# Layer norm and first projections moved into a prologue, and an even schedule of context halves and filler, in a fused attention and FFN kernel

**Profile.** How to read it: one execution, slowest core, us unless ns; L and a number is a source line. 1 busy time by engine, 2 the same in 40 slices (tenths; PEclk the granted TensorE clock), 3 DMA queues, 4 the chain that set the end, 5 groups by cost and what they waited for, 6 DMA issues and landing times.

```text
span 2421.1 us, 46300 instructions; the slowest of 8 cores (2413.5 to 2421.1 us)
## 1 busy us (share of the span) xinstructions
PE 2245.1 (93%) x16384; PEld 1110.0 (46%) x16384; DVE 1055.5 (44%) x2116; ACT 1193.4 (49%) x1386; POOL 194.9 (8%) x222
## 2 busy tenths in 40 slices
PE   3578899999899989999998999999999999999998
PEld 2244454554455545555433444444444444444444
DVE  3577654665857467475752222121312212221322
ACT  2146789899898979989895101011111101111110
POOL 1323311000000000000000000000101000000000
PEclk8789999999999999999999999999999999999999
DMA  6122113002130222320026547564655646465553
GB/s 160 51 59 66 39 37 66 20 15 51 30 64 10 34 34 41 58 43 6 12 53 171 163 145 212 152 201 148 210 154 160 199 149 209 148 209 152 170 153 105
DMA packets 117019, 251.63 MB, mean 104 GB/s; under 512 B 14656, under 2 KB 25152, under 8 KB 114496
## 3 DMA queue, kind: packets, MB, share of 16 engines
q1 hardware_dynamic: 101088, 181.03, 25.2%
q0 software_dynamic: 15712, 67.65, 12.4%
HBM read 250.72 MB, written 44.04 MB: 122 GB/s over the span
## 4 chain that ended last, share of the span: by engine, by line
PE 77%; DVE 7%; ACT 6%; issue 5%; DMA 2%; POOL 2%; DVEq 0%; SPq 0%; ACTq 0%; POOLq 0%
PE CC L548 15%; PE SS L677 13%; PE FF L548 11%; PE SS L614 8%; PE SS L691 7%; PE FF L691 7%; PE CC L677 6%; PE FF L677 6%; ACT PR L719 6%; PE SS L704 2%; POOL lnx L421 2%; PE CC L704 2%; DMA lnx<-wsc 2%; DVE nrm L775 1%; DVE lnst L861 1%
## 5 line engine op out<-in xcount | busy, mean ns | idle before, releaser
L719 ACT ACTIVATE PR<-SS 128x1024 bf16<-128x1024 f32 (+1 forms) x1088 | 1026.9, 1005 | 201.7 <-PE SS L614 185.0
L548 PE MATMUL CC<-PR,VT 64*128 64x512 bf16 (+3 forms) x4608 | 628.7, 363 | 37.7 <-DVE nrm L775 31.9
L614 PE MATMUL SS<-QK 64*128 64x512 bf16 (+3 forms) x2304 | 425.4, 363 | 56.4 <-ACT PR L719 30.5
L548 PEld LDWEIGHTS CC<-PR,VT 64*128 64x128 bf16 x4608 | 242.1, 94 | 221.5 <-issue 104.4
L677 PE MATMUL SS<-xnT,lnx 128*128 128x512 bf16 x1536 | 339.7, 379 | 2.5 <-DMA lnx<-wsc 2.5
L548 PE MATMUL FF<-xnT,wqk 64*128 64x512 bf16 x2048 | 313.7, 386 | 19.3 <-DVE xnT L803 16.8
L614 PEld LDWEIGHTS SS<-QK 64*128 64x128 bf16 x2304 | 135.1, 94 | 258.7 <-issue 192.4
L677 PEld LDWEIGHTS SS<-xnT,lnx 128*128 128x128 bf16 x1536 | 150.1, 98 | 184.4 <-issue 3.9
L691 PE MATMUL SS<-lnx,QK 128*128 128x512 bf16 x768 | 228.4, 379 | 0.0
L691 PE MATMUL FF<-lnx,QK 128*128 128x512 bf16 x768 | 228.4, 379 | 0.0
L756 ACT ACTIVATE rsc<-FF 128x512 bf16<-128x512 f32 x32 | 17.4, 596 | 374.1 <-PE FF L691 374.1
(11 more groups left out here) (74 smaller groups left out, 1626.2 us busy)
## 6 DMA issues: line engine op xcount, KB each, us to landing
lnx<-wsc SPq DMA_DIRECT2D x576, 256.0 KB, 2.8
wsc<-wf_l POOLq DMA_DIRECT2D x72, 256.0 KB, 4.4
VT<-x POOLq DMA_DIRECT2D x32, 512.0 KB, 10.3
out<-VT POOLq DMA_DIRECT2D x56, 256.0 KB, 3.6
lnx<-x SPq DMA_DIRECT2D x17, 512.0 KB, 4.5
ctx_d<-cbs SPq DMA_DIRECT2D x64, 128.0 KB, 2.4
VT<-x SPq DMA_DIRECT2D x15, 512.0 KB, 4.5
wqk<-ctx_d POOLq DMA_DIRECT2D x4, 1024.0 KB, 14.8
```

The lines of the kernel that those rows point to most:

```text
L548: return pe.matmul(out, w[r], x[r], start=start, stop=stop, skip_group_check=True, tile_position=(64 * h, 0))
L614: mm = pe.matmul(Sl[(s + 1) % 2][:, h * 512 + off:h * 512 + off + w], Ks[g % 2][64 * h:64 * h + 64, j * 128:(j + 1) * 128], q[64 * h:64 * ...
L719: act.activation(P3[s % 8][:, :, 0:w], Sl3[s % 2][:, :, 0:w], AF.Exp, scale=0.125).then_inc(s_exp, 1)
```

**Timings so far.**

| | before |
|---|---|
| device time, median of 3 | 2421.63 us (2420.83 to 2422.38) |
| profiled execution, its own time | 2422.62 us |
| its span (slowest core) | 2421.1 us |
| spans of the 8 cores | 2413.5 to 2421.1 us |
| PE busy | 2245.1 us (93%) |
| ACT busy | 1193.4 us (49%) |
| DVE busy | 1055.5 us (44%) |
| POOL busy | 194.9 us (8%) |

**Reference program.**

```python
# x: (8, 4096, 1024) f32; 16 heads of 64; hidden size 3072; integer weights scaled by 1/127
xn = (x - mean) / sqrt(var + 1e-5)                      # layer norm over 1024
q, k, v = xn @ Wq.T + bq, xn @ Wk.T + bk, xn @ Wv.T + bv
q, k = rope(q), rope(k)
attn = softmax(causal(q @ k.T / 8))                     # per head, 4096 x 4096
s = (attn @ v) @ Wo.T + bo
h = silu(xn @ wg.T) * (xn @ wu.T)
g = silu(h @ wd.T)
out = x + s * g
```

**Patch.** All of layer norm, T and the projections P and V of group 0 (32 items, npre) now run ahead of the first step, on four pairs of PSUM banks in turn (FF, two of scores, one of context). ScalarE normalises every tile, and evicts T and the keys; VectorE takes the statistics, evicts the queries and values and does the rotation (rope). GpSimd normalises nothing. The order of the groups is plain: all of group 0, then all of group 1. Context blocks have two steps each (three at the diagonal), and each half of one is put in a slot of its own, ahead of the filler in that slot. The rest of the filler (56 P and 24 V items) is dealt at a rate that follows from due dates, at most three units per slot on average. There are ten P buffers instead of eight, four V buffers instead of three (the fourth over lnx) and eight query buffers instead of ten. The conversion of the FFN's weights begins at step 20 instead of 150. The FFN's own code is as before.

```diff
-    if it == 0:
-        return [(5, [0, 1, 2])]
-    return ([(5, [0, 1, 2, 3])] + [(i + 3, [i, i + 1]) for i in range(4, 4 * it, 2)]
-            + [(4 * it + 4, [4 * it, 4 * it + 1, 4 * it + 2])])
-
-
-def group_order(nIT):
-
-    f = [(0, 0), (0, 1)] if nIT > 1 else [(0, 0)]
-    for it in range(nIT):
-        if (0, it) not in f:
-            f.append((0, it))
-        if it + 2 < nIT:
-            f.append((1, it))
-    f += [(1, it) for it in range(nIT) if (1, it) not in f]
-    return f + [(g, it) for g in range(2, NG) for it in range(nIT)]
+    return [[i, i + 1] for i in range(0, 4 * it, 2)] + [[4 * it, 4 * it + 1, 4 * it + 2]]
+
+
+VSLOT = (0, 1, 2, 3, 0, 1, 3, 2)
...
+        self.pieces, self.block_steps, self.freed, self.group_end, self.half_last = [], [], {}, {}, set()
+        halves = nblock = 0
         for G, (g, it) in enumerate(self.order):
             blocks = context_blocks(it)
             b = self.first[g, it]
-            for n, (slot, steps) in enumerate(blocks):
+            for n, block in enumerate(blocks):
                 for k in range(2):
-                    self.half_at.setdefault(b + slot + k, []).append(len(self.halves))
-                    self.halves.append(([b + i for i in steps], k ^ (nblock & 1), n == 0 and k == 0,
-                                        n == len(blocks) - 1 and k == 0, k == 0))
+                    for i in block:
+                        self.pieces.append((b + i, k ^ (nblock & 1), halves, n == 0 and k == 0 and i == 0,
+                                            n == len(blocks) - 1, i == block[0], k == 0 and i == block[0]))
+                        self.block_steps.append((b + block[0], b + block[-1]))
+                    self.half_last.add(len(self.pieces) - 1)
+                    halves += 1
+                for i in block:
+                    self.freed[b + i] = halves
...
+        f = [("T", 0, 0, 0), ("T", 0, 0, 1)]
+        for tt in range(nIT):
+            more = [[("T", 0, tt + 1, half)] if tt + 1 < nIT else [] for half in range(2)]
+            f += more[0] + [("P", 0, tt, 0)] + more[1] + [("V", 0, tt, 0)]
+        self.npre = len(f)
+        f += [("P", 1, tt, 0) for tt in range(nIT)] + [("V", 1, tt, 0) for tt in range(nIT)]
+        for g in range(2, NG):
+            f += [("P", g, tt, 0) for tt in range(nIT)]
+            if g in (3, 5):
+                f += [("V", g // 2 + 1, tt, 0) for tt in range(nIT)]
+        due, early = {}, {}
+        for kind, g, tt, _ in f[self.npre:]:
+            if kind == "V":
+                used = [g_old for g_old in range(2 * g) for v in (2 * g, 2 * g + 1) if VSLOT[g_old] == VSLOT[v]]
+                early[kind, g, tt, 0] = max([self.last_step(g_old, nIT - 1) + 7 for g_old in used] + [-1])
+                begin, end = max(early[kind, g, tt, 0], self.first[2 * g - 2, 0]), self.first[2 * g, 0] - 8
+                due[kind, g, tt, 0] = begin + (tt + 1) * (end - begin) // nIT - 20
+            else:
+                due[kind, g, tt, 0] = self.first[g, tt] - 40
+                G = self.pos[g, tt]
+                early[kind, g, tt, 0] = max([self.last_step(g - 2, nIT - 1) + 2 if g > 1 else -1]
+                                            + [self.last_step(*self.order[G - 8]) + 2 if G >= 8 else -1])
+        f[self.npre:] = sorted(f[self.npre:], key=lambda a: due[a])
         self.fill = f
+        self.due, self.early = [due[a] for a in f[self.npre:]], [early[a] for a in f[self.npre:]]
...
+    def _deal(self):
+        n = self.n
+        self.items, self.evict_at, self.fill_done, self.ends_at = {}, {}, {}, {}
+        halves = []
+        for k in range(len(self.pieces)):
+            if k == 0 or k - 1 in self.half_last:
+                halves.append([])
+            halves[-1].append(k)
+        s, h, f, units, pause, credit, gap = -1, 0, 0, 0, 0, 0.0, 0
+        while s + 1 < n or h < len(halves) or f < len(self.due):
+            slot = self.items.setdefault(s, [])
+            for _ in range(2):
+                if h == len(halves):
                     break
-                if done_units == 16:
-                    self.fill_done.setdefault(s, []).append(n)
-                    ended = s
-                    if self.fill[n][0] == "T":
-                        self._tokens(n, s)
-                    n, done_units = n + 1, 0
-            if n == len(self.fill) or early[n] > s:
-                acc = 0.0
-            acc = min(max(acc, -800.0), 2400.0)
-        assert n == len(self.fill), (n, len(self.fill))
-
-    def _vector_jobs(self, nIT):
+                oldest, newest = self.block_steps[halves[h][0]]
+                last = self.pieces[halves[h][0]][4]
+                late = oldest <= s - 8
+                if s < newest + (2 if last else 1) or (gap > s and not late) or (slot and not late):
+                    break
+                slot += ["c"] * len(halves[h])
+                h += 1
+                if h in self.group_end.values():
+                    G = [G for G, e in self.group_end.items() if e == h][0]
+                    self.ends_at.setdefault(s, []).append(G)
+                    gap = s + 3
+            if f < len(self.due):
+                rate = max(((k + 1 - f) * 16 - units) / max(self.due[k] - s - 2 * (k - f), 3)
+                           for k in range(f, len(self.due)))
+                credit = min(credit + min(rate, 3.0), 8.0)
+                while f < len(self.due) and credit >= 1 and len(slot) < 5 and s > pause and self.early[f] <= s:
+                    slot.append("f")
+                    credit -= 1
+                    units += 1
+                    if units == 16:
+                        self.fill_done.setdefault(s, []).append(self.npre + f)
+                        self.evict_at.setdefault(s + 1, []).append(self.npre + f)
+                        f, units, pause = f + 1, 0, s + 2
+            s += 1
+        assert f == len(self.due) and h == len(halves), (f, h)
+        self.last_slot = s
...
-        QK = sb("QK", [128, 10 * 512 + 2 * S], BF16)
+        QK = sb("QK", [128, 8 * 512 + 2 * S], BF16)
         VT = sb("VT", [128, 3 * nJT * 192], BF16)
-        PR = sb("PR", [128, 8 * 1024], BF16)
+        PR = sb("PR", [128, 10 * 1024], BF16)
...
+        Vs = [VT[:, i * nJT * 192:(i + 1) * nJT * 192] for i in range(3)] + [lnx[:, 0:nJT * 192]]
+        P = [PR[:, i * 1024:(i + 1) * 1024] for i in range(10)]
...
+        pre = [FF, SS[:, 0:1024], SS[:, 1024:2048], CC]
+        s_pev = [sem(f"s_pev{i}") for i in range(4)]
...
-                    for r0 in plan.xnorm_at.get(s, []):
-                        if r0 < 8:
-                            continue
-                        pool.wait_ge(s_rstd, r0 // 2 + 1)
-                        for rt in range(r0, r0 + 2):
-                            pool.wait_ge(s_fill, tokens_done(rt - 3))
-                            pool.tensor_scalar(xnb[rt % 3], xl[rt % 6], lnag[:, 2 * rt:2 * rt + 1], lnsc[:, rt:rt + 1],
-                                               ALU.subtract, ALU.mult).then_inc(s_xnp, 1)
...
-                    if s >= 150 and s % 12 == 0 and converted < NWT:
+                    if s >= 20 and s % 12 == 0 and converted < NWT:
...
-                        if n >= 1:
-                            pe.wait_ge(s_fev, 2 * n)
+                        if n < NPRE:
+                            both = pre[n % 4]
+                            if n >= 4:
+                                pe.wait_ge(s_pev[n % 4], 2 * (n // 4))
+                        else:
+                            both = FF
+                            if n > NPRE:
+                                pe.wait_ge(s_fev, 2 * (n - NPRE))
+                        out = [both[:, 0:512], both[:, 512:1024]]
                         rt = 4 * tt + 2 * half
...
+                for _ in range(16 * NPRE):
+                    next(filler)
+                for k in range(4):
+                    pe.wait_ge(s_pev[k], 2 * len(range(k, NPRE, 4)))
+                piece = 0
...
-                    for _ in range(plan.fill_units.get(s, 0)):
-                        next(filler)
-                    for k in plan.half_at.get(s, []):
-                        ps, second, first, last, begins = plan.halves[k]
-                        g, it, _ = plan.steps[ps[0]]
+                    for item in plan.items.get(s, []):
+                        if item == "f":
+                            next(filler)
+                            continue
+                        p, way, half, first, last, begins, new = plan.pieces[piece]
+                        g, it, i = plan.steps[p]
                         G = plan.pos[g, it]
-                        if k > 0 and second != plan.halves[k - 1][1]:
-                            pe.wait_ge(s_ctx, 2 * k)
-                        if begins and not last:
-                            pe.wait_ge(s_exp, ps[-1] + 1)
+                        if begins and not new:
+                            pe.wait_ge(s_ctx, 2 * half)
```

(196 more changed lines are left out.)

161 lines of the change are left out of this document (56 added, 105 removed).

**Outcome.** New time over old: 1.0239, so slower.

| | before | after |
|---|---|---|
| device time, median | 2422.38 us | 2480.37 us |
| ratio, 95% interval | | 1.0239 (1.0221 to 1.0257) |
| profiled execution, its own span | 2421.1 us | 2478.8 us |
| PE busy | 2245.1 us | 2281.8 us (92%) |
| ACT busy | 1193.4 us | 1245.4 us (50%) |

The kernel became 2.4% slower, 58 us. Ratios leave out executions in which one die ran at a lower clock than the other.

A forecast was written before the change was run, and what follows sets the result against it. Up to about 1303 us, the exponential stream and its start were taken as the bound; 125 + 132 + 136 + 857 = 1250 us, plus the FFN's unchanged 1,118, gave 2368 us, between 2335 and 2405 in 8 cases of 10.

The forecast's parts named there:

- the expectation, held at 0.91: Whole kernel: chance 0.91 that it gets faster, against 0.03 for within 0.2% and 0.06 for slower.
- VectorE's work per block: Prologue: statistics, rope and evictions on VectorE take 12 to 13 us per 512 tokens; eight blocks make 100 us.
- The term: Prologue: eight blocks of VectorE work, 100 us, become 125 us with filling and draining the chain.
- a possible limit: Prologue: TensorE may set its length instead of VectorE if the clock stays low; no size given.
- Groups 0 to 5: Attention's other 816 steps: filler per step as before, less waiting, 1.05 us a step, 857 us.
- an even order: Steps with filler: even order removes part of the 0.12 us waiting per step, from 1.07 to 1.05 us.
- The next group: Attention's group before the last: half the usual filler, about 1.00 us a step, 136 us.
- the last: Attention's last group, 136 steps: no filler, 0.97 us a step, 132 us.
- the part behind the last exponential: FFN after attention: stays as it was, 1,118 us.
- The way to the other side: Prologue 165 us at TensorE's 0.71 clock and x loads, middle steps 1.07 or 1.09 us: 2441 us; slower 0.06.

**Why the prediction was wrong.**

The forecast was a gain: 2368 us, between 2335 and 2405. Measured were 2480 us against 2422 before. The direction failed, and with it the expectation, held at 0.91, that the kernel would be faster.

**The main cause: the prologue is a ring of waits, and its length is paid in full.** Each of the 1,088 steps of attention needs an exponential on ScalarE, and none runs during the prologue (the layer norm, transposes and first projections now put ahead of attention). The prologue takes 204.4 us. The kernel before had begun its exponentials at 44.0 us and had done the first two groups at 449.0 us; after the change they were done at 496.1 us, 47 us later, although the 272 steps themselves, now unmixed, took only 291.7 us. For these groups to be done as early as before, the prologue could have lasted 449.0 - 291.7 = 157 us; for the whole kernel, which lost 11 us more behind them, 147. In the prologue no engine was full: between 60 and 120 us TensorE was busy 34.8 us, VectorE 24.8, ScalarE 24.5. A block of 512 tokens took 24.0 us, in which VectorE waits 7.3 us for the projection before it evicts the queries, the shift for ScalarE stands behind that eviction, rope stands behind ScalarE's eviction of the keys, and the next statistics behind rope. With nothing but VectorE's order in the prologue changed (statistics and shifts first, rope a block later) the first exponential came at 146.1 us and the kernel took 2422.8 us, ratio 1.0013 (0.9992 to 1.0034) to the kernel before. So this order is worth 58 us, as much as the slowdown. What was lost behind the first two groups mostly remains in that kernel too: it is 8 us ahead of the kernel before when they are done, at 440.8 us, and gives that back by the end.

**Where the forecast went wrong: a sum of busy times stood for the length of a chain.** It added VectorE's work per block, 12 to 13 us, times eight, and 25 us for filling and draining: 125 us. The work itself was not sized too low: VectorE was busy 86.8 us in the first 200 us. But the loop over the blocks issues each engine's work in one fixed order, and an operation that is ready waits behind one that is not. The ring had to be walked in the diff: which operation stands ahead of `ln_shift(4 * u + 2)` and what it waits for. The Trainium skill says as much of these engines, in "PSUM — Partial Sum Buffer", section "Engine vs sequencer instructions": "ScalarE/VectorE/GpSimdE queues are strict FIFO." The trace agrees: ScalarE idles 6.47 us until a shift of 0.15 us that came right behind the 0.75 us eviction for which VectorE had itself idled 7.32 us. With the shift alone put ahead of that eviction, ScalarE waited 8.5 us for shifts instead of 51.0, and the kernel took 2448.3 us. The term measured 204.4 us instead of 125, which is 79 of the 111 us between 2368 and the span of 2478.8. The order explains 58 of the 79. The other 21 remain in the reordered kernel, where a block takes 14.7 to 16.1 us: TensorE, whose work the forecast named as a possible limit and did not add up, is then the fullest engine (47.5 of 60 us, VectorE 44.0).

**The other terms.** Groups 0 to 5 were put at 1.05 us a step, 857 us, because an even order should take away waiting; they took 879.4 us (groups 0 and 1 took 291.7, groups 2 to 5 587.7), 1.08 a step, 22 us more. The pace in the middle was the old one: 857 exponentials in 920 us against 859. Putting the context halves back in the blocks and slots of before, alone, gave 2473.6 us, 7 us less than the changed kernel, so the new placement removed no waiting. In groups 2 to 6 ScalarE waited 82.8 us for scores, against 65.6 in the kernel before. The next group, put at 136 us, took 140.9; the last, put at 132, took 133.2; the part behind the last exponential, put at 1118, took 1120.8. The errors, 79.4 + 22.4 + 4.9 + 1.2 + 2.8, make up the 111 us.

**The way to the other side** that the forecast named had the right term, a long prologue, and the wrong reason. It blamed the low clock and the loads of x, at 165 us, and gave the kernel 2441 us. Loads were not it: VectorE waited 15 us for x in all, and in the kernel with the reordered VectorE the same loads ran at 152 GB/s against 105 in the same window. The clock does not explain the loss either. It was 0.78 in the changed prologue from 60 to 120 us, and the first half of the projection P took 3.46 us there against 1.90 for the second, about 1.6 us of each block of 24.0. The reordered kernel, with a clock of 0.83, had the same slow first half (3.40 us against 1.90) and none of the loss.

**Unmixed work can come out equal to mixed work.** The Trainium skill advises, in "Perfetto Trace Analysis", section "Optimization Strategy", that where the most contended engine changes over time, interleaving such regimes may help. The kernel before did that; with a well ordered prologue the unmixed kernel came out equal, 1.0013 with an interval that holds 1. The runs neither confirm nor refute the advice, for the two kernels differ in buffers and in the deal of the filler as well: the mixed one had its first exponential 102 us earlier than the reordered one (44.0 us against 146.1) and took 110 us longer over groups 0 and 1 (405.0 against 294.7).

**What stays open.** On the slowest core groups 2 to 6 took 9 us more than before, and 3 us more with the old placement of the context halves (722.4 us); by the medians of the eight cores the loss is 5 us, and the placement explains about 1 of them. The rest was not isolated; it may lie in the new deal of the filler. Nor was it settled what the short query blocks at the head of each group wait for: holding the context back for two slots instead of three, which did away with the slots that hold four or six, made the kernel 9 us slower, on another chip, where the kernel before was 2 us slower too.

**What to carry to other kernels.**

When work is taken out of an overlap and put in front, write down the ring for one block (which operation stands ahead of which on every engine, and what each waits for) and sum its lengths; the busy time of the fullest engine is only a lower bound, here 13.9 us of TensorE per block (34.8 us in 60, times 24.0) against 24.0 us. If in a loop over several engines no engine is full and each waits for another, try the order first: operations that feed another engine go ahead of those that wait for one, and long work with a late consumer (rope here) can run one block behind. Before spreading work more evenly, look whether the pace is set by unevenness at all: here the steps kept theirs, 857 exponentials in 920 us against 859.

**What the hardware showed that was not expected.**

- TensorE slowed down and sped up again in each block of the prologue, after idle stretches of a few us: in a block of 24 us the first half of P took 3.46 us, behind an idle time of 5.79 and one of 0.81 us, and its second half, with the same 16 matmuls, 1.90 us. The granted clock was 0.50 from 106.7 to 108.4 us and 1.00 from 110.3 to 112.1 us; in the six blocks in the middle the first half took 3.35 to 3.60 us and the second 1.90 each time. From 60 to 120 us the granted clock was 0.78 on average. The Trainium skill, "TensorE: Matmul & The Clock Gate", section "Loop structure matters more than you think", has it that the loop nest decides whether matmuls stay at the full clock. The trace agrees in part: with another order of the loop on VectorE the clock was 0.83, but with the shift alone put ahead it was 0.77, and that kernel was 32 us faster than this one all the same.
- The same eviction of transposed tokens (128x1024 bf16 out of PSUM) takes 1.00 to 1.01 us on ScalarE (two in a row 1.91), where the kernel before did it on VectorE in 0.69 us; four of them per block lie on ScalarE now.
